# A four-layer decoder on one core: the last layer's cross attention written as an unrolled pipeline, joined with the norm, router logits and choice of the last feed-forward

## The diff under test

The cross attention is unrolled, with two buffers for queries, scores, probabilities and scores' PSUM banks, and TensorE is given the next group's scores before the present group's probabilities. All memory tiles (ctx and ctxT, 4 MB) are among the phase's weights and are loaded in the phase before. The mask's penalty is one 512-column product per group, placed ahead of the scores, and its values are computed by GpSimd. The second norm, its transposes, the router logits and the choice of experts run per group inside the same block, and the stores of x and of the normed rows to DRAM are issued per group. The first block of `phase_ffn3` is gone; the choice's results lie in the unused tiles of x.

```diff
@@ -3491,127 +3491,365 @@

+def views_xattn3(arena):
+    return (arena[:, 0:BATCH * D].rearrange("p (g t d) -> p g t d", g=GROUPS, t=TG),
+            arena[:, BATCH * D:2 * BATCH * D].rearrange("p (g c t) -> p g c t", g=GROUPS, c=KC))
+
+
 def loads_xattn3(k, arena):
-    return []
+    ctx, ctxT = views_xattn3(arena)
+    rows = k.ins["ctx"].rearrange("(g t) p d -> g p t d", g=GROUPS)
+    cols = k.ins["ctxT"].rearrange("(c p) (g t) -> g p c t", p=P, g=GROUPS)
+    return [(ctxT[:, g], cols[g]) for g in range(GROUPS)] + [(ctx[:, g], rows[g]) for g in range(GROUPS)]
+
+
+def routing_views(k):
+
+    flat = k.x[:, BATCH:, :].rearrange("p t d -> p (t d)")
+    left = flat[:, 0:BATCH * (EXPERTS + DUMMY)].rearrange("p (b e) -> p b e", b=BATCH)
+    at = BATCH * (EXPERTS + DUMMY)
+    return left, flat[:, at:at + BATCH * EXPERTS].rearrange("p (b e) -> p b e", b=BATCH)


 def phase_xattn3(k, arena, own, after):
...
+    XT, S, R, O = k.psum[0:2], k.psum[2:4], k.psum[4], k.psum[5:7]
+    L = [k.psum[7], S[0], k.psum[7], S[1]]
+    TURNS = [("q", 0), ("q", 1)]
+    for g in range(GROUPS):
+        TURNS += [("q", g + 2)] if g + 2 < GROUPS else []
+        TURNS += [("r", g - 1)] if g >= 1 else []
+    TURNS += [("r", GROUPS - 1)]
...
         @block.sync
         def _(sp):
...
+            after(sp)
             sp.dma_start(allowed[:, :, :], k.ins["mask"].rearrange("(a g t) l -> a g (t l)", a=1, g=GROUPS))\
                 .then_inc(mask_loaded.sem, 16)
...
+            sp.dma_start(gate[:, :, :], chunks(k.ins["l3f_gateT"])).then_inc(gate_loaded.sem, 16)
+            sp.wait_ge(*zeros_set(0, 1))
+            sp.dma_start(acc[ROWS:ROWS + P, :], zeros[:, :]).then_inc(rows_stored.sem, 16)
+            sp.dma_start(rows[ROWS:ROWS + P, :], zeros[:, :]).then_inc(rows_stored.sem, 16)
+            for g in range(GROUPS + 1):
+                if g < GROUPS:
+                    sp.wait_ge(*x_added(0, TG * (g + 1)))
+                    sp.dma_start(acc[g * T:(g + 1) * T, :].rearrange("(b p) d -> p b d", p=P),
+                                 k.x[:, of_group(g), :]).then_inc(rows_stored.sem, 16)
+                if g >= 1:
+                    sp.wait_ge(*xn_ready["r"](0, 2 * g))
+                    sp.dma_start(rows[(g - 1) * T:g * T, :].rearrange("(b p) d -> p b d", p=P),
+                                 xr[:, of_group(g - 1), :]).then_inc(rows_stored.sem, 16)
+            sp.wait_ge(*rows_stored(0, 32 + 32 * GROUPS))
...
+            def rates(m, g):
...
+            def penalties(g):
+                pool.wait_ge(*mask_loaded(0, 16))
+                pool.tensor_scalar(neg[:, g, :], allowed[:, g, :], -NEG, NEG, ALU.mult, ALU.add).then_inc(neg_ready.sem, 1)
+
+            pool.memset(zeros[:, :], 0.0).then_inc(zeros_set.sem, 1)
+            rates("q", 0)
+            penalties(0)
+            rates("q", 1)
+            penalties(1)
+            pool.memset(logit[:, :, EXPERTS:], -3e38).then_inc(dummies.sem, 1)
+            rates("q", 2)
+            penalties(2)
+            rates("q", 3)
+            penalties(3)
+            for g in range(GROUPS):
+                rates("r", g)
...
+            def turn_copy(m, g):
+                n = TURNS.index((m, g))
+                into = xqT if m == "q" else xrT
+                if g >= 2:
+                    act.wait_ge(*(scores_psum if m == "q" else logits_psum)(0, g - 1))
+                for u in range(2):
+                    act.wait_ge(*turned(0, 2 * n + u + 1))
+                    act.activation(into[:, g % 2, :, half(u)], XT[u][:, :].rearrange("p (c t) -> p c t", c=KC),
+                                   ACT.Copy).then_inc(turn_copied.sem, 1)
+
+            turn_copy("q", 0)
+            turn_copy("q", 1)
+            for g in range(GROUPS):
+                act.wait_ge(*scores_ready(0, g + 1))
+                act.activation(sc[:, g % 2], sc[:, g % 2], ACT.Exp, scale=D ** -0.5).then_inc(probs_ready.sem, 1)
+                act.wait_ge(*pT_psum(0, g + 1))
+                if g >= 2:
+                    act.wait_ge(*out_psum(0, 2 * (g - 1)))
+                act.activation(pT[:, g % 2], R[:, :].rearrange("p (t l) -> p t l", t=TG),
                                ACT.Copy).then_inc(pT_ready.sem, 1)
...
+                if g + 2 < GROUPS:
+                    turn_copy("q", g + 2)
+                if g >= 1:
+                    turn_copy("r", g - 1)
+            turn_copy("r", GROUPS - 1)
+            act.wait_ge(*shifted(0, 1))
+            act.activation(chosen[:, :, :], chosen[:, :, :], ACT.Exp).then_inc(exps_ready.sem, 1)
...
+            def stats(m, g):
+                n = "qr".index(m)
+                if m == "r":
+                    dve.wait_ge(*x_added(0, TG * (g + 1)))
+                for b in tiles(g):
+                    last = dve.bn_stats(bn[:, n, b, :], k.x[:, b, :])
+                last.then_inc(stats_ready[m].sem, 1)
+                dve.wait_ge(*stats_ready[m](0, g + 1))
+                dve.memset(k.spare[:, :], 0.0)
+                for b in tiles(g):
+                    last = dve.bn_aggr(mv[:, n, b, :], bn[:, n, b, :])
+                last.then_inc(var_ready[m].sem, 1)
+
+            def normalize(m, g):
...
+            def shift(g):
+                s = S[g % 2][:, :].rearrange("p (t m) -> p t m", t=TG)
+                dve.wait_ge(*scores_psum(0, g + 1))
+                dve.tensor_reduce(mx[:, g % 2, :, 0], s, AX.X, ALU.max).then_inc(max_ready.sem, 1)
+                if g >= 2:
+                    dve.wait_ge(*pT_psum(0, g - 1))
+                dve.wait_ge(*max_ready(0, g + 1))
+                dve.tensor_tensor(sc[:, g % 2], s, mx[:, g % 2].broadcast_to([P, TG, P]),
                                   ALU.subtract).then_inc(scores_ready.sem, 1)

...
+            def divisor(g):
...
+            def add(g):
+                for t, b in enumerate(tiles(g)):
+                    dve.wait_ge(*out_psum(0, 2 * g + t // 2 + 1))
+                    dve.scalar_tensor_tensor(k.x[:, b, :], O[t // 2][:, t % 2 * D:(t % 2 + 1) * D],
+                                             den[:, g % 2, t, :], k.x[:, b, :], ALU.mult,
                                              ALU.add).then_inc(x_added.sem, 1)
...
+            def choose(g):
...
+            stats("q", 0)
+            stats("q", 1)
+            normalize("q", 0)
+            stats("q", 2)
+            normalize("q", 1)
+            dve.wait_ge(*dummies(0, 1))
+            for g in range(GROUPS):
+                shift(g)
+                if g == 0:
+                    stats("q", GROUPS - 1)
+                if g + 2 < GROUPS:
+                    normalize("q", g + 2)
+                if g >= 1:
+                    normalize("r", g - 1)
+                divisor(g)
+                if g == GROUPS - 1:
+                    choose(0)
+                add(g)
+                stats("r", g)
+            choose(1)
+            normalize("r", GROUPS - 1)
+            choose(2)
+            choose(3)
+            dve.tensor_tensor(chosen[:, :, :], logit[:, :, 0:EXPERTS],
...
+            def turn(m, g):
+                n = TURNS.index((m, g))
+                source = [xq[:, g % 2, t, :] if m == "q" else xr[:, g * TG + t, :] for t in range(TG)]
+                for u in range(2):
+                    pe.wait_ge(*xn_ready[m](0, 2 * g + u + 1))
+                    if n >= 1:
+                        pe.wait_ge(*turn_copied(0, 2 * (n - 1) + u + 1))
+                    for v in range(2):
+                        for c in range(KC):
+                            at = c * 2 * P + v * P
+                            last = pe.transpose(XT[u][:, at:at + P], source[2 * u + v][:, c * P:(c + 1) * P], k.c["ident"])
+                    last.then_inc(turned.sem, 1)
+
+            def penalty(g):
+                pe.wait_ge(*neg_ready(0, g + 1))
+                if g >= 2:
+                    pe.wait_ge(*scores_ready(0, g - 1))
+                pe.matmul(S[g % 2][:, :], k.c["ones"][0:1, :], neg[:, g, :], start=True, stop=False)
+
+            def score(g):
+                pe.wait_ge(*turn_copied(0, 2 * TURNS.index(("q", g)) + 2))
                 for t in range(TG):
                     at = slice(t * P, (t + 1) * P)
                     for c in range(KC):
...
+                        last = pe.matmul(S[g % 2][:, at], xqT[:, g % 2, c, at], ctxT[:, g, c, at], start=False,
+                                         stop=t == TG - 1 and c == KC - 1)
                 last.then_inc(scores_psum.sem, 1)
...
+            def turn_probs(g):
+                pe.wait_ge(*probs_ready(0, g + 1))
+                if g >= 1:
+                    pe.wait_ge(*pT_ready(0, g))
                 for t in range(TG):
...
+                    last = pe.transpose(R[:, t * P:(t + 1) * P], sc[:, g % 2, t, :], k.c["ident"])
                 last.then_inc(pT_psum.sem, 1)
...
+            def weigh(g):
+                pe.wait_ge(*pT_ready(0, g + 1))
                 for t in range(TG):
...
+                    if g >= 1 and t % 2 == 0:
```

(165 more changed lines are left out.)

180 lines of the change are left out of this document (removed).

## What the kernel has to compute

```python
def _L3_xattn_ref(hidden_states, memory_tokens, memory_mask):      # 16 x 128 x 256
    scale = 1.0 / sqrt(256)
    scores = einsum('bsd,bmd->bsm', hidden_states, memory_tokens) * scale
    scores = where(memory_mask[:, None, :], scores, -1e30)
    attn = softmax(scores, axis=-1)
    readout = einsum('bsm,bmd->bsd', attn, memory_tokens)
    return where(any(memory_mask, axis=-1)[:, None, None], readout, 0)

def _L3_ffn_ref(hidden_states, gate_w, w1, w2, w3):                # 8 experts, 2 chosen
    x = hidden_states.reshape(-1, 256)
    probs = softmax(x @ gate_w.T, axis=-1)
    top_w, top_i = top_k(probs, 2)
    top_w = top_w / sum(top_w, axis=-1, keepdims=True)
    ...
    for e in range(8):
        h = silu(x @ w1[e].T) * (x @ w3[e].T)
        out = out + w_dense[:, e:e + 1] * (h @ w2[e].T)
...
x = x + _L3_attn_ref(_layernorm(x), ...)
x = x + _L3_xattn_ref(_layernorm(x), ctx_2048, mask_BxS2_bk0)
x = x + _L3_ffn_ref(_layernorm(x), L3_ffn_gate_w, L3_ffn_w1, L3_ffn_w2, L3_ffn_w3)
```

## Baseline

| | |
|---|---|
| median of three timed runs | 2508.0 us |
| profiled execution's own time | 2514.24 us |
| its span in the profile | 2512.5 us |
| PE (TensorE matmul) busy | 2146.1 us, 85% |
| DVE (VectorE) busy | 1568.4 us, 62% |
| ACT (ScalarE) busy | 1239.0 us, 49% |
| POOL (GpSimd) busy | 251.8 us, 10% |
| mean granted TensorE clock | 0.909 |

### Its profile

How to read it: one execution, slowest core, us unless ns; L and a number is a source line. 1 busy time by engine, 2 the same in 40 slices (tenths; PEclk the granted TensorE clock), 3 DMA queues, 4 the chain that set the end, 5 groups by cost and what they waited for, 6 DMA issues and landing times. The chain is left out here.

```text
span 2512.5 us, 46674 instructions
## 1 busy us (share of the span) xinstructions
PE 2146.1 (85%) x18849; PEld 1602.9 (64%) x18849; DVE 1568.4 (62%) x2963; ACT 1239.0 (49%) x2455; POOL 251.8 (10%) x235
## 2 busy tenths in 40 slices
PE   7979979799889797999878999759799665999996
PEld 5644438466645686555556766548566455999996
DVE  4433476566355897787656866787567345667773
ACT  3226714444366443655436644635478212666663
POOL 0010000000010000000000000000100011344442
PEclk9969989899889898999989999879799655999998
DMA  2010000100110002000010010000000123666663
GB/s 93 29 69 10 2 30 34 34 1 1 37 36 2 31 1 67 1 1 1 1 30 1 8 58 0 34 1 1 1 2 2 42 97 115 204 210 210 207 201 94
DMA packets 62598, 125.55 MB, mean 50 GB/s; under 512 B 16008, under 2 KB 45321, under 8 KB 62249
## 3 DMA queue, kind: packets, MB, share of 16 engines
q1 hardware_dynamic: 53578, 110.83, 13.1%
q0 software_dynamic: 8832, 12.06, 2.3%
HBM read 109.18 MB, written 15.80 MB: 50 GB/s over the span
## 5 line engine op out<-in xcount | busy, mean ns | idle before, releaser
L248 PE MATMUL ps<-all_xnT,all_w 128*128 128x512 f32 (+2 forms) x496 | 252.9, 648 | 10.0 <-DVEq L1823 5.4
L256 PE MATMUL ps<-ffn_xh,ffn_wh 128*128 128x256 f32 x644 | 185.3, 288 | 1.5 <-DVE ffn_xl L4062 1.5
L256 PE MATMUL ps<-ffn_xh,ffn_wl 128*128 128x256 f32 x644 | 183.5, 285 | 0.0
L256 PE MATMUL ps<-ffn_xl,ffn_wh 128*128 128x256 f32 x644 | 183.4, 285 | 0.0
L248 PEld LDWEIGHTS ps<-all_xnT,all_w 128*128 128x128 f32 (+2 forms) x496 | 92.0, 200 | 117.4 <-issue 105.2
L210 POOL TENSOR_TENSOR all_rstd<-all_mv,all_cst 128x4 f32<-128x4 f32 x46 | 9.4, 204 | 1563.4 <-DVE all_mv L193 1563.4
L4057 DVE TENSOR_TENSOR ffn_wl<-ffn_fresh,ffn_wh 128x1792 fp32r<-128x1792 f32 x69 | 139.4, 2023 | 26.3 <-ACT ffn_wh L3935 26.3
L1840 DVE SCALAR_TENSOR_TENSOR attn_xc<-attn_cx,all_w,attn_xc 128x512 f32<-128x512 f32 (+1 forms) x144 | 107.3, 750 | 58.1 <-ACT attn_xc L1690 54.7
L256 PEld LDWEIGHTS ps<-ffn_xh,ffn_wh 128*128 128x128 f32 x644 | 124.8, 194 | 1.9 <-DVE ffn_xl L4062 1.9
L256 PEld LDWEIGHTS ps<-ffn_xl,ffn_wh 128*128 128x128 f32 x644 | 124.8, 194 | 0.0
L256 PEld LDWEIGHTS ps<-ffn_xh,ffn_wl 128*128 128x128 f32 x644 | 124.6, 194 | 0.0
(11 more groups left out here) (460 smaller groups left out, 5746.9 us busy)
## 6 DMA issues: line engine op xcount, KB each, us to landing
ffn_fresh<-in_l3f_w SPq DMA_DIRECT2D x69, 896.0 KB, 4.8
all_w<-in_ctxT SPq DMA_DIRECT2D x8, 512.0 KB, 6.9
xattn_ctxT<-in_ctxT SPq DMA_DIRECT2D x8, 512.0 KB, 4.1
all_x<-in_x_rows SPq DMA_DIRECT2D x4, 512.0 KB, 7.4
all_x<-x_seq SPq DMA_DIRECT2D x4, 512.0 KB, 5.2
all_w<-in_ctx SPq DMA_DIRECT2D x4, 512.0 KB, 3.9
all_w<-in_l2x_o SPq DMA_DIRECT2D x1, 2048.0 KB, 9.5
all_w<-in_l2f_up SPq DMA_DIRECT2D x1, 2048.0 KB, 9.3
```

Source lines behind the costliest of these rows:

```text
L248: last = pe.matmul(out, w[:, c, n0:n1], k.xnT[:, c, a:b], start=start and c == 0, stop=stop and c == KC - 1)
L256: last = pe.matmul(out, a, b, start=start and n == 0, stop=stop and n == 2)
```

## A guess before measuring

The order of the work bounds the stretch, no engine is full: start 8, TensorE 57, stalls 5, tail 15 make 85 us instead of 118, 33 saved; leaning partly faster, 38 saved, 2470 us, range 2453 to 2483.

## Measured

Change in run time: -2.3%.

The changed kernel takes 2451.7 us (median of four runs, 2445.4 to 2454.2), beside 2510.4 us for the kernel before (four runs, 2507.8 to 2513.5). The ratio is 0.9765, with a 95% interval of 0.9742 to 0.9787. A second series of four runs, with seven of the kernel before, gave 2452.8 beside 2504.4 us: 0.978, interval 0.9744 to 0.9817.

What follows compares the result with a forecast made beforehand.

Steps and rivals of the forecast that it cites:

- What bounds it before: Stretch from first statistics to end of choice, 118 us: the order of the work bounds it, no engine is full.
- The loads leave the path: Cross attention: memory loads no longer hold up the stretch; 9.8 us of TensorE's idle time waits for memory tiles.
- TensorE's own work at about the same slow clock: First scores to last weighing: 57 us of TensorE work at about the old slow clock, with 5 us of stalls.
- this case: Stretch with TensorE granted full speed: its work falls toward 35 us, and about 52 us are saved.
- the lean: Choice of the slower-clock case with part of the stretch faster: about 38 us saved, kernel at 2470 us.
- VectorE's additions and statistics bind: Stretch with TensorE at full speed: VectorE's additions and statistics become the limit, saving about 52 us.
- The start, 8 us: Beginning of the stretch until the first scores: estimated at 8 us.
- the tail, 15 us: Serial end after the last weighing: last group's addition, statistics, norm, transposes, logits and choice, 15 us.
- The way to the other side: VectorE's fixed order blocks TensorE, streams and stores add waits: stretch 120 us, kernel 2512 us; slower by over 0.3%: 0.01.

## Afterwards

### Why the time fell by more than was forecast

**The main cause.** The time fell because the stretch between the last attention and the expert lists shrank from 120.2 to 66.2 us, in three steps that were each measured. With the memory loads moved ahead and nothing else, it was 104.1 us (16.2 less; kernel at 0.994 of before). With the cross attention made a pipeline as well, it was 78.7 us (25.4 less; 0.983). With the router's norm, logits and choice joined in, it was 66.2 us (12.5 less; 0.9765, and 0.978 when timed again). The three give 54.1 us: 27.4 us less idle time of TensorE and 26.6 us less busy time, 75.4 us before at a mean granted clock of 0.58 and 48.8 us after at 0.75. The loads took away 7.7 us of idle and 8.4 of busy time, the pipeline 10.0 and 15.4, and the joining 9.7 and 2.8, since it hides behind the cross attention work that had followed it. Part of the busy time is not clock: the penalties, 12.7 us before and 5.4 after, also changed their form. That fewer waits are what raised the clock is shown for the loads, where nothing else was changed; for the pipeline it is the likely reading, as its parts came together. More was saved than forecast because the middle of the stretch, from the first score to the last weighing (probabilities times memory), ran mostly at full clock and took 40.6 us, where 62 had been counted at half clock.

**What bounds it before: right.** The forecast said that the order of the work bounds the stretch and that no engine is full. TensorE was busy for 75 of 120 us, VectorE for 52, and the same work fits in 66 us.

**The loads leave the path: right, and worth more than their wait.** The forecast gave TensorE's waits for memory tiles as 9.8 us and no price of its own to their end. Taking only them away saved 16.2 us: the last group's tile of scores then took 0.71 us where it had taken 1.22, and TensorE's busy time in the loop fell from 58.2 to 49.8 us. The granted clock of the loop rose from 0.57 to 0.64. The Trainium skill, "TensorE: Matmul & The Clock Gate", section "HAM oscillation — how this bites in real kernels", describes a loop in which a long wait for DMA between two pieces of work throttles the engine, so that the next piece starts cold. The trace agrees for the scores: behind waits of 3.2 us they ran at half clock, and behind 0.8 us at full clock in the last two groups. The weighings stood at half clock either way.

**"TensorE's own work at about the same slow clock", 57 us and 5 of stalls: the step that failed.** This term, from the first score to the end of the last weighing, measured 1965.57 to 2006.12 = 40.6 us instead of 62:

```profile
1965.60:2006.10 40.50, 34.00 (x184) 28.11 (x184) 30.26 (x109) 9.91 (x17) 5.56 (x9) 0.84 0.20 65
```

TensorE was busy for 34 us of it and idle for 6.5, so the stalls were sized well and the clock of the work was not. The 21.4 us are the whole miss: with 40.6 us in place of 62 the forecast's own sum gives 64 us instead of 85, and about 2453 us for the kernel. The engine was granted full speed from about 1967 to 1990 us, where a weighing of four tiles took 1.99 us and not 3.78, and a group's scores without the penalty 2.05 us and not 4.9. Of the weighings only the last two were slower, with 3.13 and 3.76 us. The forecast named this case, with 52 us saved, and the stretch from the first statistics to the end of the choice did shrink by 53. It leaned away because the stretches before had stayed near half speed when TensorE was briefly full. The profile of the kernel before holds rows for both cases. The first of these windows is the end of the attention, the second the scores and penalties of the second group:

```profile
1957.00:1963.00 6.00, 3.67 (x72) 2.62 (x70) 1.27 (x3) 0.80 (x2) 0.00 (x0) 1.00 0.01 3
...
1993.00:1999.00 6.00, 6.00 (x21) 4.65 (x20) 0.00 (x0) 0.00 (x0) 0.00 (x0) 0.50 0.00 0
```

So the lean had a row behind it, but one taken between the waits that the change removes, and the kernel as a whole had a mean granted clock of 0.909. That the amount of work had been counted rightly, two things show. Summed up at the half-clock durations of their rows, the products of this part come to about 60 us, as an estimate: scores 19.5, weighings 15.1, transposed probabilities 4.5, four groups' transposes 7.9, three penalties 6.2 and two groups' logits 6.8. And with every product made twice, which gives TensorE at full clock about the rate of half clock, this part took 67.4 us, and the kernel 32 us more.

**"VectorE's additions and statistics bind" at full speed: seen in the first half, open in the second.** In the windows at full clock VectorE is busy for 5.7 to 5.9 of 6 us. Behind 1990 us, at a lower clock, it waits for the weighings again, 2.0 and 2.8 us. When added products that nobody reads raised the clock of this part from 0.84 to 0.89, it stayed at 40.7 us and the kernel's time didn't change (2450.2 and 2452.8 us). That fits VectorE as the limit, but the added products took TensorE's time too and did not hold the clock at full, so that it isn't shown what a full clock to the end would give.

**The start, 8 us, and the tail, 15 us: nearly right.** From the first statistics to the first score 10.1 us passed, since TensorE turns two groups and makes a penalty at half clock before it. From the last weighing to the end of the choice 14.6 us passed. With 40.6 in the middle that makes 65.3 us for what was forecast as 85 and was 118 before.

**The way to the other side: did not happen.** VectorE's fixed order over both norms, which could have blocked TensorE at every step, left TensorE gaps of 1.1 and 0.8 us in the second and third group and 3.5 us in the last. The last of them is of the kind that was feared: the fourth group's scores were done at 1987.2 us, and VectorE, which had to add the third group's result first, came to them at 1996.0.

**The place of the scores** in TensorE's queue is only a part of this. With the next group's scores moved behind the weighing, 2.2 us gaps came back in three groups, the part from the first score to the last weighing took 47.1 us instead of 40.6, and the kernel took 7 to 8 us more: the transposes and logits of the second norm fill the queue as well.

### What to carry to other kernels

Read a stage at half clock twice: once with the durations as they are, and once with those of full clock, and ask of the change which of the two its gaps will allow. Taking out a wait that breaks up TensorE's work is worth more than the wait (16.2 us here for 9.8 us of waits). And where TensorE at full clock has caught up with VectorE, as in the windows in which VectorE is busy for 5.7 to 5.9 of 6 us, look next at VectorE's 48 us; no run here tried that.

### What the runs showed of the hardware

TensorE can be busy without a break and stay at half clock. The changed kernel's products for the expert lists, 128 x 92 with 16 weight loads and 16 products at a time, filled two whole windows behind the stretch:

```profile
2035.00:2041.00 6.00, 6.00 (x30) 6.00 (x30) 4.15 (x9) 2.80 (x2) 0.00 (x0) 0.50 0.10 43
2041.00:2047.00 6.00, 6.00 (x30) 6.00 (x30) 2.45 (x5) 0.00 (x0) 0.00 (x0) 0.50 0.00 0
```

Inside the pipeline the clock fell during the weighing that starts at 1990.19 us (3.13 us, where full clock takes 1.99 and half clock 3.78), right behind 16 logit instructions of 8 columns (1988.48 to 1990.33 us), with no gap longer than 0.8 us in the 10 us before. In a kernel with added products that nobody reads, one of 128 columns between every two tiles of logits and others in the gaps, the window of 1987 to 1993 us stood at 1.00 and that of 1993 to 1999 us too. Which of the added products did it wasn't separated. But in the same kernel the clock fell earlier, inside the second group's weighing (3.68 us from 1978.91 us), with no 8-column product in the stretch until then. And the kernel before ran its attention at 1.00 with TensorE busy for 3.7 of 6 us, and the scores and penalties of the second group, 7.6 us without a gap, at 0.50. So no simple rule of the clock comes out of these traces.

For the one-partition penalties few wide instructions were cheaper than many narrow ones: 32 instructions of 128 columns took 12.7 us at about half clock, 8 of 512 columns 5.4 us at mixed clock. At half clock a pair of 128 columns took 0.79 us and a pair of 512 columns 2.07 us; at full clock the pair of 512 took 1.12 us.
